# Causal mask of the transposed scores by a full-width TensorE matmul, feed-forward norm on VectorE, reordered fill and instruction lists

**Trace summary.** One profiled execution on the slowest core, in us unless ns is written; L12 is line 12 of the kernel. 1 busy time (PEld: TensorE's weight loads), 2 busy tenths in 40 slices (PEclk: granted clock), 3 DMA queues, 4 the chain that ended last, 5 costly groups with the idle time before them and its releaser, 6 DMA issues.

```text
span 144.9 us, 4607 instructions
## 1 busy us (share of the span) xinstructions
PE 131.8 (91%) x1425; PEld 90.7 (63%) x1425; DVE 123.3 (85%) x375; ACT 101.2 (70%) x233; POOL 103.6 (72%) x209
## 2 busy tenths in 40 slices
PE   5859999999699999899998997999999998997993
PEld 1535566677255575666564764467777776886982
DVE  5699899996659899889989988999999899879751
ACT  4425585976437988888988897888778784846260
POOL 8852947599979999999979988943645478367100
PEclk9999999999869999999999999999999999999999
DMA  4994111001000000005000000000000000000031
GB/s 112 371 404 69 43 39 34 14 13 33 28 1 5 5 21 23 24 4 151 20 21 20 6 21 18 18 17 14 14 3 1 11 4 9 4 4 6 21 94 37
DMA packets 7343, 6.37 MB, mean 44 GB/s; under 512 B 3928, under 2 KB 6424, under 8 KB 7320
## 3 DMA queue, kind: packets, MB, share of 16 engines
q1 hardware_dynamic: 5984, 3.89, 9.5%
q10 hardware_dynamic: 1336, 2.19, 4.6%
HBM read 4.01 MB, written 0.52 MB: 31 GB/s over the span
## 4 chain that ended last, share of the span: by engine, by line
PE 47%; POOL 20%; DVE 13%; issue 12%; ACT 4%; DMA 3%; SPq 0%; POOLq 0%; DVEq 0%
PE psO L1905 6%; PE psB L1985 6%; PE psB L1888 5%; PE psX L1994 5%; POOL pt L517 5%; PE psA L1868 4%; POOL frs L433 3%; PE psX L1925 3%; DMA x<-x_in 3%; POOL xb L496 2%; POOL hid L480 2%; POOL xr L470 2%; DVE mxn L1263 2%; PE psK L1730 2%; PE psO L1758 2%
## 5 line engine op out<-in xcount | busy, mean ns | idle before, releaser
L1263 DVE TENSOR_REDUCE mxn<-psA 128x4 f16<-128x480 f32 x64 | 39.6, 651 | 1.0 <-PE psA L1868 0.9
L855 ACT ACTIVATE pt<-psB 120x512 f32<-120x512 f32 x64 | 36.1, 601 | 4.2 <-PE psB L1888 3.3
L1888 PE MATMUL psB<-qs,kbd 100*120 100x128 f16 x256 | 23.5, 223 | 0.0
L1868 PE MATMUL psA<-kbd,qs 100*128 100x480 f16 x64 | 22.9, 369 | 0.6 <-ACT upc L890 0.3
L1888 PEld LDWEIGHTS psB<-qs,kbd 100*120 100x120 f16 x256 | 19.5, 133 | 2.6 <-DMA qs<-sht 0.3
L1905 PE MATMUL psO<-pt,vx 120*18 120x128 f32 x512 | 20.6, 281 | 0.5 <-POOL pt L517 0.2
L517 POOL TENSOR_SCALAR_AFFINE_SELECT pt<-pt 120x444 f32<-120x444 f32 x32 | 19.0, 612 | 0.7 <-ACT pt L855 0.6
L1905 PEld LDWEIGHTS psO<-pt,vx 120*18 120x18 f32 x512 | 11.6, 99 | 7.5 <-issue 2.9
L426 POOL TENSOR_TENSOR rs<-ve,mhalf 128x1 f32<-128x1 f32 x24 | 13.3, 558 | 3.7 <-DVE ve L1169 3.7
L415 POOL CAST qx<-qf 128x256 f16<-128x256 f32 x15 | 5.9, 397 | 10.3 <-DVE qf L1254 10.3
L914 ACT ACTIVATE ht<-psB,b1c 128x128 f32<-128x128 f32 x32 | 9.1, 374 | 5.9 <-PE psB L1985 5.3
(11 more groups left out here) (160 smaller groups left out, 333.7 us busy)
## 6 DMA issues: line engine op xcount, KB each, us to landing
wf<-w_ffn ACTq DMA_DIRECT2D x1, 768.0 KB, 8.1
kbd<-kh SPq DMA_DIRECT2D x32, 15.0 KB
wf<-w_ffn SPq DMA_DIRECT2D x1, 512.0 KB, 3.9
ev<-xhl SPq DMA_DIRECT2D x32, 1.5 KB
out<-x SPq DMA_DIRECT2D x8, 64.0 KB, 1.6
qi<-q_in ACTq DMA_DIRECT2D x1, 384.0 KB, 10.4
x<-x_in SPq DMA_DIRECT2D x1, 384.0 KB, 9.2
ki<-k_in SPq DMA_DIRECT2D x1, 360.0 KB, 5.9
```

The lines of the kernel that those rows point to most:

```text
L855: act.activation(pt[:, u % PR, :], psB[0:KK, u % 2, :], ACT.Exp).then_inc(s_exp, 1)
L1263: dve.tensor_reduce(mxn[:, j % 2, g:H:G], psA[:, u % 2, 0:PER * KK].rearrange("p (i k) -> p i k", i=PER), AX.X, ALU.max, negate=True).then ...
L1868: pe.matmul(psA[:, u % 2, 0:PER * KK], qs[0:KP, j % QS, g, :], kbd[:, :, g, b, :], start=ly == 1, stop=True).then_inc(s_a, 1)
L1888: mm = pe.matmul(psB[0:KK, u % 2, i * 128:(i + 1) * 128], kbd[:, i, g, b, :], qs[0:KP, j % QS, g, :], start=ly == 1, stop=True, skip_group ...
```

**Old kernel.**

| what | value |
|---|---|
| median of 3 runs | 145.93 us (145.1 to 146.82) |
| profiled execution | 146.81 us, span 144.9 us, granted TensorE clock 0.988 |
| TensorE matmul busy | 131.8 us, 91% |
| VectorE busy | 123.3 us, 85% |
| GpSimd busy | 103.6 us, 72% |
| ScalarE busy | 101.2 us, 70% |
| chain that ended last | PE 47%, POOL 20%, DVE 13%, issue 12%, ACT 4%, DMA 3% |

**Task.**

```python
# layer 0 attention
scores = jnp.einsum('bhqd,bhkd->bhqk', q, k) / np.sqrt(HEAD_DIM)
causal = jnp.triu(jnp.ones((q_len, k_len), jnp.bool_), k=1)
scores = jnp.where(causal[None, None], NEG_INF, scores)
attn = jax.nn.softmax(scores, axis=-1)
out = jnp.einsum('bhqk,bhkd->bhqd', attn, v)
# layer 0 feed-forward: _act_quant(x) rounds x * 127 / max|x|,
# _weight_quant(w) rounds w / mean|w| and clips it to -1..1
gate = jax.nn.silu(_bitlinear(x, w_gate))
up = _bitlinear(x, w_up)
return _bitlinear(gate * up, w_down)
# the whole
x = x + _L0_xattn_ref(_layernorm(x), ctx_1024, ctx_1024, ...)
x = x + _L0_ffn_ref(_layernorm(x), ...)
x = x + _L1_xattn_ref(_layernorm(x), ctx_1024, ...)
x = x + _L1_ffn_ref(_layernorm(x), ...)
```

**Patch.**

`pass_b` of layer 0 masks all 128 queries of each head with its first matmul (512 columns in place of 68), and the 32 `cut` selections are gone, so `values` waits for the exponential alone. The norm ahead of the first feed-forward moves from GpSimd (`tensor_scalar`) to VectorE (`scalar_tensor_tensor` with the reciprocal root broadcast); the second feed-forward's norm takes that form too. In the fill: the sums of absolute weights go from VectorE (one reduction) to ScalarE (three activations with an accumulator), the clipping of the weights from VectorE to GpSimd, the centering matrix, the identities and the scaled query bias to ScalarE; the first load of the context holds one batch in place of two; the ones rows of batch 1 come with its keys, without a load; the 768 KB of feed-forward weights are loaded later. The lists of all five engines are placed anew; the whole reordering is not shown, only its beginning on TensorE.

```diff
@@ pass_b, values
                 if ly == 0:
-                    pe.matmul(psB[0:KK, u % 2, :].rearrange("p (i s) -> p i s", i=PER)[:, :, 0:NS], ibf[0:KK, 0:KK],
-                              maskb[:, 0:NS].unsqueeze(1).to_broadcast([KK, PER, NS]), start=True, stop=True,
+                    pe.matmul(psB[0:KK, u % 2, :], ibf[0:KK, 0:KK],
+                              maskb[:, :].unsqueeze(1).to_broadcast([KK, PER, 128]), start=True, stop=True,
                               skip_group_check=True)
...
-                pe.wait_ge(s_cut if ly == 0 else s_exp, u + 1)
+                pe.wait_ge(s_exp, u + 1)
@@ gpsimd
-            def cut(j, g):
-
-                u = G * j + g
-                pool.wait_ge(s_exp, u + 1)
-                p = pt[:, u % PR, :].rearrange("p (i s) -> p i s", i=PER)[:, :, NS:128]
-                pool.affine_select(p, p, pattern=[[0, PER], [1, 128 - NS]], base=NS, channel_multiplier=-1,
-                                   compare_op=ALU.is_ge, fill=0.0).then_inc(s_cut, 1)
...
-            def norm_ffn(b):
-                pool.wait_ge(s_frs, b + 1)
-                if b >= 2:
-                    pool.wait_ge(s_xr2, b - 1)
-                    pool.wait_ge(s_xmax, b - 1)
-                pool.tensor_scalar(xr[:, b % 2, :], x[:, b, :], fmv[:, b % 2, 0:1], frs[:, b % 2:b % 2 + 1],
-                                  ALU.subtract, ALU.mult).then_inc(s_xr, 1)
+            def clip_weights():
+
+                pool.wait_ge(s_wt, 3)
+                pool.tensor_scalar(wtmp2[:, :, :], wtmp[:, :, :], ROUND, 1.0, ALU.subtract, ALU.min).then_inc(s_wc, 1)
+                pool.wait_ge(s_wc, 1)
+                pool.tensor_scalar(wq[:, :, :], wtmp2[:, :, :], -1.0, None, ALU.max).then_inc(s_wq, 1)
+
+            def spread_bv():
+
+                pool.wait_ge(d_xt0, 16)
+                pool.tensor_copy(bvb[:, :, :], bvc[:, :].unsqueeze(2).to_broadcast([128, L, D])).then_inc(s_bvb, 1)
@@ vector
-            def weight_means():
-                dve.wait_ge(d_wf0, 16)
-                dve.tensor_reduce(wsum[:, :], wf0[:, :, :], AX.X, ALU.add,
-                                  apply_absolute_value=True).then_inc(s_ws, 1)
-
...
+            def norm_ffn(b):
+                dve.wait_ge(s_frs, b + 1)
+                if b >= 2:
+                    dve.wait_ge(s_xr2, b - 1)
+                dve.scalar_tensor_tensor(out=xr[:, b % 2, :], in0=x[:, b, :], scalar=fmv[:, b % 2, 0:1],
+                                         in1=frs[:, b % 2:b % 2 + 1].to_broadcast([128, D]), op0=ALU.subtract,
+                                         op1=ALU.mult).then_inc(s_xr, 1)
@@ scalar
+            def center():
+
+                act.wait_ge(d_qi, 16)
+                act.wait_ge(s_init, 2)
+                act.activation(cen[:, :], i32[:, :], ACT.Identity, bias=ncen[:, :], scale=1.0).then_inc(s_cen, 1)
...
+            def weight_means():
+                act.wait_ge(d_wf0, 16)
+                for w in range(3):
+                    act.activation(wtmp[:, w, :], wf0[:, w, :], ACT.Abs, accum_out=wsum[:, w:w + 1]).then_inc(s_ws, 1)
@@ sync
-            sp.dma_start(ki[:, 0:KI_C + KF * KK], k_in[:, 0:KI_C + KF * KK]).then_inc(d_ki, 16)
+            sp.dma_start(ki[:, 0:KI_C + KK], k_in[:, 0:KI_C + KK]).then_inc(d_ki, 16)
...
-                    sp.dma_start(kbd[i:3 * R:PER, i, :, b, :], kf[i:3 * R:PER, b, :, :]).then_inc(d_kf[b], 16)
+                    sp.dma_start(kbd[i:KP:PER, i, :, b, :], kf[i:KP:PER, b, :, :]).then_inc(d_kf[b], 16)
@@ the list of TensorE, its beginning
             project_q(0)
+            warm_up(1, 2)
             project_kf(1, 0)
             project_kf(1, 1)
+            turn_qa(0)
+            project_q(1)
+            pass_a(0, 0)
             project_kf(1, 2)
             project_kf(1, 3)
-            project_q(1)
-            turn_qa(0)
+            pass_a(0, 1)
             project_k(0, 0)
+            warm_up(2, 2)
+            turn_qa(1)
             project_v(0)
-            pass_a(0, 0)
-            pass_a(0, 1)
...
```

More of the change, by code:

```diff
@@ L561, in _ @@
             hi_q(2)
-            cut(0, 0)
-            cut(0, 1)
             split_q(2)
             hi_q(3)
-            cut(0, 2)
+            spread_bv()
+            rstd(4)
+            rstd(5)
             split_q(3)
[L568 to L574, removed]
             add_bias(0)
             add_bias(1)
+            hi_q(4)
+            split_q(4)
+            rstd(6)
+            rstd_ffn(0)
@@ L577, in _ @@
             add_bias(2)
[L578 to L581, removed]
+            hi_q(5)
+            x_round(0)
+            split_q(5)
+            clip_weights()
+            x_scales(0)
+            x_up(0)
+            rstd_ffn(1)
+            hidden(0)
+            x_round(1)
+            x_scales(1)
+            hi_q(6)
+            split_q(6)
+            h_scale(0)
+            x_up(1)
+            rstd_ffn(2)
+            rstd(7)
+            hidden(1)
@@ L582, in _ @@
+            x_round(2)
             add_bias(3)
+            h_scale(1)
+            x_scales(2)
             add_bias(4)
[L584 to L593, removed]
-            add_bias(5)
[L595 to L599, removed]
@@ L621, in _ @@
-            rstd(8)
[L622 to L629, removed]
+            split_q(7)
+            rstd_ffn(3)
+            hidden(2)
+            x_scales(3)
+            x_round(3)
+            rstd(8)
+            x_up(3)
             hi_q(8)
-            x_scales(3)
-            cut(5, 2)
+            h_scale(2)
+            rstd(9)
+            rstd_ffn(4)
@@ L673, in _ @@
             add_bias(9)
+            add_bias(10)
+            hi_q(9)
+            split_q(9)
+            rstd_ffn(5)
+            hidden(4)
+            h_scale(3)
+            rstd(10)
+            x_scales(5)
+            x_round(5)
+            hi_q(10)
+            split_q(10)
+            add_bias(11)
+            x_up(5)
+            rstd_ffn(6)
+            h_scale(4)
+            hidden(5)
+            rstd(11)
+            x_round(6)
             hi_q(11)
+            x_scales(6)
+            x_up(6)
@@ L675, in _ @@
+            split_q(11)
             h_scale(5)
-            x_up(6)
             rstd_ffn(7)
-            norm_ffn(7)
-            split_q(11)
+            add_bias(12)
+            rstd(12)
+            hidden(6)
+            x_round(7)
             x_scales(7)
-            rstd(12)
+            h_scale(6)
             x_up(7)
-            x_round(7)
-            hidden(6)
             hi_q(12)
-            add_bias(10)
-            add_bias(11)
             split_q(12)
             hidden(7)
-            h_scale(6)
@@ L693, in _ @@
             hi_q(13)
-            add_bias(12)
             split_q(13)
             rstd(14)
+            add_bias(13)
+            zero_pairs()
+            add_bias(14)
+            add_bias(15)
+            rstd(15)
             hi_q(14)
             split_q(14)
-            rstd(15)
             rstd1(0)
-            add_bias(13)
+            rstd1(1)
+            add_bias1(0)
+            add_bias1(1)
             hi_xn(0)
@@ L723, in _ @@
             part_odd(3)
+            add_bias1(3)
+            rstd1(5)
             hi_xn(5)
+            rstd1(6)
             part_odd(4)
-            rstd1(6)
+            add_bias1(4)
+            hi_xn(6)
             rstd1(7)
-            hi_xn(6)
+            add_bias1(5)
             part_odd(5)
@@ L937, in _ @@
             hi_kf(0, 3)
+            identities()
+            scale_bq(0)
+            spread_ka(1)
             hi_kf(1, 0)
             hi_kf(1, 1)
+            copy_qsa(0)
+            load_ffn0()
             hi_kf(1, 2)
             hi_kf(1, 3)
-            spread_ka(1)
-            copy_qsa(0)
+            send_kf(1, 2, 4)
+            hi_k(0, 0)
             copy_v(0)
-            hi_k(0, 0)
-            send_kf(1, 2, 4)
-            copy_v(1)
             copy_qsa(1)
             hi_k(0, 1)
+            weight_means()
+            copy_v(1)
+            shift_first()
+            send_k0(0, 1, 0, 4)
             copy_v(2)
-            shift_first()
+            exp(0, 0)
+            copy_qsa(2)
+            hi_k1(0)
+            exp(0, 1)
             copy_v(3)
-            hi_k1(0)
-            exp(0, 0)
-            exp(0, 1)
+            load_bias()
+            exp(0, 2)
+            exp(0, 3)
             center_copy(1)
-            exp(0, 2)
-            copy_qsa(2)
-            exp(0, 3)
             hi_k1(1)
-            scale_weights()
             copy_ov(0)
@@ L989, in _ @@
             tanh(1)
-            scale_h(0)
+            copy_hqt(0)
             copy_up(1)
-            copy_hqt(0)
-            exp(4, 0)
-            exp(4, 1)
             copy_ov(3)
             copy_qsa(6)
+            exp(4, 0)
+            copy_xqt(2)
+            exp(4, 1)
+            scale_h(1)
+            copy_ot(3)
             exp(4, 2)
-            copy_xqt(2)
             exp(4, 3)
             tanh(2)
-            copy_ot(3)
```

(233 more changed lines are left out.)

608 lines of the change are left out of this document (253 added, 355 removed).

**After the run.** Slower: a run takes 6.6% more time than it did.

The changed kernel took 155.56 us (median of 4 runs, 154.89 to 158.14) against 145.51 us for the kernel before in the same runs: 1.066 times as long, interval 1.056 to 1.076. The forecast was 141.4 us. The profiled execution took 158.14 us, above the other three, with a span of 156.3 us; waits late in its trace are somewhat longer than in a usual one, the hole at 41 us is not (a near copy of the kernel, profiled at 155.53 us, shows it at 6.9 us).

A forecast was written before the change was run, and what follows sets the result against it. GpSimd's in-order list was taken as the limit, VectorE close behind: GpSimd's relief some 4 us, VectorE's lighter list about 2, earlier first scores 0.5, less 2 for TensorE, give 4.5 us, hence 141.4 us, range 137.5 to 146.0.

The forecast's parts named there:

- 2 to 4 us of GpSimd's load: Clipping of the feed-forward weights, moved to GpSimd: estimated to add 2 to 4 us there, once.
- 25 us removed: Taken off GpSimd: 32 selections, 19.0 us, and eight norms, 6.4 us; about 22 us net after the clipping.
- the limit of the middle stage: From roughly 29 to 95 us, GpSimd's in-order list was taken as the limit, with VectorE close behind.
- its relief: Relieving GpSimd was to shrink VectorE's idle time in two stretches, with its neighbours, by some 4 us.
- a lighter VectorE: VectorE's lighter list in the middle stage was to give about 2 us.
- The added mask columns: 32 mask matmuls going from 68 to 512 columns: 6.1 us more on TensorE, of which 2 us show.
- The strongest rival named: TensorE full in the middle stage: 6.1 us show whole, only 4 come back, 148 us; slower by over 1%: 0.11.
- VectorE was to end 4 us lighter: VectorE gains eight norms, 2.7 us at 339 ns each, and loses weight sums, 1.7 us, both clips and some constants.
- earlier first scores: In the fill, the first scores were to come earlier and give 0.5 us.

**Why the prediction was wrong.**

**The main cause of the slowdown is the clipping of the feed-forward weights on GpSimd.** The forecast was 141.4 us, and the kernel took 155.56. The two clipping operations on 128 x 1536 elements (the clip, below) took 5.42 and 4.09 us there; VectorE had done them in 1.00 and 1.22 us. They held GpSimd from 38.05 to 47.64 us, and TensorE's first gate matmul, which needs the result, waited for 6.70 us, with ScalarE and VectorE idle behind it for 7 us each. With the clip back on VectorE the changed kernel took 151.48 us (1.036 of before, against 1.066): 4.1 of the 10 us lost came back. With the clip alone moved to GpSimd, in the kernel before with the full-width mask and no selections, the time went from 146.22 to 156.45 us, which is as much as the whole change lost. Set 8.4 us earlier in GpSimd's list it still took 155.55 us, since then a bias addition and with it the first attention residual waited for 7.7 us. So the clip on GpSimd is enough by itself for a loss of this size, but not all of the changed kernel's loss: about 5 us of it stay open.

| kernel | first tanh starts, us | time, us | ratio to before |
|---|---|---|---|
| before | 41.62 | 145.51 | 1 |
| before, full mask, no selections | 39.80 | 146.22 | 1.003 |
| the same, norm on VectorE | 39.03 | 148.31 | 1.015 |
| full mask, no selections, clip on GpSimd behind the first rounding | 48.46 | 156.45 | 1.073 |
| the same, clip on GpSimd as early as its input | 49.56 | 155.55 | 1.062 |
| changed | 48.37 | 155.56 | 1.066 |
| changed, clip on VectorE | 44.82 | 151.48 | 1.036 |
| the same, norm on GpSimd | 42.65 | 151.28 | 1.039 |

The first tanh shows the hole, but it does not foretell the time: 39.03 us goes with a slower kernel than 41.62 us.

Point by point:

- **The clip was put down as 2 to 4 us of GpSimd's load, to be set against 25 us removed (the selections and the norm).** This is the step that failed. The size was off, 9.5 us, and no row stood behind it; worse, it was added to a total, though it is a single block in an in-order list that stands between the weights and the first gate matmul. Twenty-five microseconds freed in small pieces over 60 us do not pay for one block of 9.5 us on the path. The profile of before had the price. Another `tensor_scalar` of GpSimd, the rounding, took 373 ns on 128 x 128 elements, and twelve times the elements make an estimated 4.5 us for one operation and 9 us for both (at the norm's 805 ns it would have been twice that):

```profile
L441 POOL TENSOR_SCALAR xr<-xr,xa 128x128 f32<-128x128 f32 x8 | 3.0, 373 | 1.4 <-DVE xa L1337 1.1
```

- **GpSimd's list was taken as the limit of the middle stage, and its relief as worth 4 us, with 2 us more from a lighter VectorE.** The runs do not bear it out. With the 32 selections taken off GpSimd, 19.0 us, and the mask widened for them, the kernel took 146.22 us, 1.003 of before (0.998 to 1.007). With the norm moved too, 25.4 us off GpSimd, it took 148.31 us, 1.015. And the changed kernel with the clip on VectorE, at 151.48 us, still lies above the 146.0 us at which the forecast's range ended: the price of the clip alone does not account for the miss. The chain of waits of before named GpSimd for 20% of the span, but VectorE's waits for it were short: the largest sum was 3.1 us, over 6 waits, for the norm:

```profile
DVE xa L1323 <- POOL xr L470: 3.1, 6, 1.4
```

  A likely reading, which no run shows apart, is that where two lists are both nearly full, the chain crosses the one that was last by a little, and freeing it uncovers the next: with the selections gone VectorE was busy for 18.30 of the 20 us from 40 to 60, and with the norm moved too for 18.87. No run took the selections off without widening the mask, so a gain and a cost that cancel are not ruled out.
- **The added mask columns were to cost 6.1 us of TensorE, of which 2 show.** The price was right: the chain advances by 0.22 us for 512 columns, so by about 0.19 for 444. Whether 2 us show is not settled. Narrowing the mask to 68 columns again, in the changed kernel, left it at 155.46 us (1.041 to 1.079 of before), which rules out the whole 6.1 us but could hide 2. There the wait for the weights had room to take up what was saved before it; after it, no gain showed either.
- **The strongest rival named was TensorE full, 148 us.** The side was right, the mechanism was not, as the narrowed mask shows for the changed kernel. A wait for the moved weights was not among the ways to end slower, and the range of 137.5 to 146.0 us had no room for it.
- **VectorE was to end 4 us lighter.** It went from 123.3 to 122.7 us, 0.6 us lighter. The norm was priced at the 339 ns of `tensor_scalar`; in its new form it took 526 ns on average, 344 to 1271, 1.5 us more for the eight. Two operations on the first queries' halves grew from 0.59 to 1.66 us besides. In the lists of before the norm's move raised the time from 146.22 to 148.31 us; under the new lists (clip on VectorE, norm on GpSimd: 151.28 us against 151.48) it did not show.
- **The reworked fill was to give 0.5 us by earlier first scores.** The first row maximum began at 17.76 us where it had begun at 15.32, since VectorE waited 3.28 us for the first keys' high halves, which ScalarE made behind two transfers it was issuing. The first reciprocal of the softmax sums came at 32.03 instead of 29.26 us. With those transfers issued later the row maximum began at 16.32 us and the time did not fall (150.35 us, against 149.87 without that swap), but TensorE's granted clock was 0.66 from 10 to 20 us in that trace.

What stays open: with the clip on VectorE, 5 us above the kernel before remain. In the traces 3.2 of them are there when the first tanh starts (44.82 against 41.62 us). The clip in its new place, just ahead of a row maximum, makes TensorE wait 1.88 us, and the granted clock between 40 and 50 us is 0.83. But with the norm back on GpSimd that wait was 2.11 us, the clock 1.00 and the first tanh at 42.65 us, and the time was the same, so this stretch is not shown to explain the rest. One difference was not tested: ScalarE finished scaling the weights at 37.20 us in the changed kernel and at 28.11 before, so the clip could not go back to its old place at 32 us on VectorE. Which part of the fill and of the reordered lists makes up the rest was not isolated; putting three shift transfers ahead of key transfers gave 149.87 us, not clearly different from 151.48.

**What to carry to other kernels.**

When an operation moves to another engine, look up its time on that engine at its size, and then ask what stands behind it in that engine's list and who waits for its result; a one-off block of several microseconds is priced by that wait, not by the engine's total. An engine's share of the chain of waits is not what its relief gives: here it was 20% of the span, the others' waits for it were short (VectorE's at most 1.4 us, 3.1 in sum), and 19.0 us taken off it, with the mask widened for them, left the time at 1.003. Test the removal alone before building a new order of lists upon it.

**What the runs showed of the hardware.**

**GpSimd on large element-wise work.** The same `tensor_scalar` on 128 x 1536 f32 took 5.38 to 5.42 us on GpSimd and 0.95 to 1.00 on VectorE (5.4 times and more); the second, to bf16, 4.09 against 0.96 to 1.22. The Trainium skill, "GPSIMD Engine Reference", section 4.1 "Engine selection", has VectorE for element-wise work and GpSimd as about 2 times slower for two inputs, and roughly at line rate for one. VectorE is the faster in this trace too; the size does not agree, for these one-input operations: the measured 3.4 to 5.7 times decides.

**VectorE and GpSimd holding each other up.** A norm in the form with two operands from SBUF (the inverse root broadcast as the second) took 344 ns at its shortest and 1271 at its longest. The longest began 0.14 us behind a GpSimd product, and ended 0.15 us after it (timeline of the changed kernel):

```profile
88.47 1.26 POOL L471 TENSOR_TENSOR hid<-upc,gate 128x512 f32<-128x512 f32 x1
...
88.61 1.27 DVE L1272 SCALAR_TENSOR_TENSOR xr<-x,fmv,frs 128x128 f32<-128x128 f32 x1
```

The Trainium skill, "SBUF — State Buffer", section "Who interferes with whom", says that a VectorE instruction with two SBUF inputs contends with a GpSimd instruction that reads SBUF, and that the one that starts later is blocked for the whole of the other; this pair agrees with it nearly: 0.15 us is less than the 0.34 that the shortest takes. In the same trace a norm that began at 49.69 us, 0.23 us ahead of such a product, took 0.34 us. No run here took the contention away by itself.

**The clock behind a hole.** A stall of TensorE cost more than its length here. Behind the 6.7 us hole the 32 value matmuls, which advance the chain by 1.00 us elsewhere, took 1.84:

```profile
49.61 1.84 PE psO L1866 x32
...
57.24 1.00 PE psO L1866 x32
```

With the hole of 7.98 us the granted clock from 40 to 60 us was 0.74 and the kernel took 10.2 us more; without one, in the kernel before with the full mask alone, the clock was 1.00. Full speed is 2.4 GHz and the lower level 1.2 GHz, so these means are stretches spent in part at the lower.
